# Group products ahead of a convolution chunk that is split in thirds, and filtered rows loaded one chunk at a time

**Trace summary.** One profiled execution on the slowest core, in us unless ns is written; L12 is line 12 of the kernel. 1 busy time (PEld: TensorE's weight loads), 2 busy tenths in 40 slices (PEclk: granted clock), 3 DMA queues, 4 the chain that ended last, 5 costly groups with the idle time before them and its releaser, 6 DMA issues.

```text
span 4128.1 us, 151185 instructions
## 1 busy us (share of the span) xinstructions
PE 3416.2 (83%) x60162; PEld 2476.8 (60%) x60162; DVE 2872.2 (70%) x4489; ACT 2195.2 (53%) x2845; POOL 884.0 (21%) x484
## 2 busy tenths in 40 slices
PE   2888969889797987969879698897978879799895
PEld 1665656656565665656656566565666657568561
DVE  6656848677584876948778486785958759486663
ACT  1335646455563655646556464554646556465655
POOL 0312313122130321202113031221312213022210
PEclk9998989999898999989999899998989989899996
DMA  9959789887888979879898898888989798796767
GB/s 223 223 129 227 215 207 250 214 231 217 208 239 198 248 193 224 230 198 245 210 227 225 200 245 205 224 221 201 250 206 235 202 221 239 197 257 188 192 175 208
DMA packets 401352, 892.52 MB, mean 216 GB/s; under 512 B 78660, under 2 KB 202692, under 8 KB 396996
## 3 DMA queue, kind: packets, MB, share of 16 engines
q1 hardware_dynamic: 235140, 532.37, 51.6%
q10 hardware_dynamic: 165440, 349.67, 31.2%
HBM read 569.77 MB, written 311.95 MB: 214 GB/s over the span
## 4 chain that ended last, share of the span: by engine, by line
PE 48%; DMA 21%; issue 13%; DVE 7%; SPq 4%; ACT 3%; ACTq 2%; POOL 0%; DVEq 0%; POOLq 0%
PE ps L578 36%; DMA x<-s_x_split 7%; PE ps L600 6%; DMA planes<-s_x_split 4%; DMA s_dw_out<-work 4%; DMA gt<-in_x 3%; PE ps L670 3%; PE ps L672 2%; DMA x<-s_dw_out 2%; DVE x L836 2%; DVE st L707 1%; DVE work L825 1%; DMA xt<-in_x 1%; SPq L232 1%; SPq L241 1%
## 5 line engine op out<-in xcount | busy, mean ns | idle before, releaser
L578 PE MATMUL ps<-zh,wt 64*64 64x448 f16 (+1 forms) x34560 | 1952.8, 343 | 138.8 <-issue 95.8
L578 PEld LDWEIGHTS ps<-zh,wt 64*64 64x64 f16 x34560 | 1242.9, 108 | 698.6 <-issue 343.8
L378 POOL TENSOR_TENSOR zl<-z,zh 128x896 f16<-128x896 f32 x448 | 866.9, 1935 | 2789.0 <-ACT z L412 2783.6
L578 PE MATMUL ps<-zl,wt 64*64 64x448 f16 (+1 forms) x17280 | 1165.8, 340 | 8.7 <-issue 8.5
L578 PEld LDWEIGHTS ps<-zl,wt 64*64 64x64 f16 x17280 | 668.7, 108 | 208.4 <-issue 23.9
L409 ACT ACTIVATE zh<-xt,v 128x896 f16<-128x896 f32 x448 | 509.3, 1137 | 446.6 <-PE ps L578 221.4
L600 PE MATMUL ps<-x,w1n 64*64 64x448 f32 x3584 | 516.7, 605 | 274.9 <-DMA x<-s_dw_out 146.7
L836 DVE SCALAR_TENSOR_TENSOR x<-ps,v,xt 64x448 f32<-64x448 f32 x896 | 611.5, 683 | 13.4
L844 DVE BATCH_NORM_STATS2 st<-x 128x6 f32<-128x448 f32 x896 | 516.5, 618 | 15.5
L825 DVE SCALAR_TENSOR_TENSOR gt<-gt,v,x 128x896 f32<-128x896 f32 x224 | 332.1, 1482 | 262.2 <-ACT gt L442 200.1
L825 DVE SCALAR_TENSOR_TENSOR work<-work,v,x 128x896 f32<-128x896 f32 x224 | 336.7, 1503 | 249.5 <-DMA x<-s_x_split 234.0
(11 more groups left out here) (96 smaller groups left out, 2107.1 us busy)
## 6 DMA issues: line engine op xcount, KB each, us to landing
xt<-in_x SPq DMA_DIRECT2D x454, 224.0 KB, 5.6
xt<-in_x ACTq DMA_DIRECT2D x442, 224.0 KB, 4.5
xs<-in_x SPq DMA_DIRECT2D x244, 224.0 KB, 6.3
planes<-s_x_split SPq DMA_DIRECT2D x256, 196.0 KB, 6.1
s_dw_out<-work ACTq DMA_DIRECT2D x256, 196.0 KB, 3.5
x<-s_dw_out SPq DMA_DIRECT2D x224, 224.0 KB, 5.7
x<-s_x_split SPq DMA_DIRECT2D x896, 56.0 KB, 3.6
out_y<-gt ACTq DMA_DIRECT2D x224, 224.0 KB, 4.7
```

The costliest lines, as they stand in the source:

```text
L378: nc.gpsimd.tensor_tensor(zl[:, ring(c), 1:W + 1], z32[:, c % 2], zh[:, ring(c), 1:W + 1], ALU.subtract).then_inc(zl_done, 1)
L578: ins = nc.tensor.matmul(ps[tile_of(h, g), conv_bank(c) + g, e * W:(e + nr) * W], wt[halves[h], hl, 3 * ky + kx, :], zz[halves[h], row:row ...
```

**Timings so far.**

| | before |
|---|---|
| median of 3 runs | 4113.12 us |
| profiled execution, its own time | 4129.97 us |
| its span | 4128.1 us |
| granted TensorE clock, mean | 0.925 |
| TensorE products (PE) busy | 3416.2 us, 83% |
| VectorE (DVE) busy | 2872.2 us, 70% |
| ScalarE (ACT) busy | 2195.2 us, 53% |
| GpSimd (POOL) busy | 884.0 us, 21% |
| DMA, mean | 216 GB/s |
| chain that ended last | PE 48%, DMA 21%, issue 13%, DVE 7%, SPq 4%, ACT 3% |

**Reference program.**

```python
x = x + conv3x3(gn(x), weight masked by output and input channel) + bias   # gn: 32 groups of 2 channels
y = gn(x)
x1, x2 = y[:, :16], y[:, 16:]
x1 = dwconv(dwconv(x1, w_1xk, b_1xk), w_kx1, b_kx1)     # 31 taps along a row, then 31 along a column
out = gelu(einsum("bchw,oc->bohw", concat(x1, x2), w1) + b1)   # exact gelu
x = x + out
```

**Modification.** The two group products move ahead of chunk 1, and the chunk is cut in three parts by kernel row: two parts stand between the group products and the two products that spread the scale, and the third behind these. The filtered rows are loaded chunk by chunk: 5 chunks in `between`, then chunk j+5 at step j of `phase`, on 7 semaphores in turn. The body of `conv_part` is that of the former `conv_chunk`.

```diff
-    DG = 4
+    DR = 7
...
-        d_in = [sem(f"d_in{k}") for k in range(CH // DG)]
+        d_in = [sem(f"d_in{k}") for k in range(DR)]
...
-            def load_d(q):
-                k = DG * BL
+            def load_d(j):
                 for h in range(2):
-                    r = HH * h + k * q
-                    sp.dma_start(x1[C * h:C * h + SPLIT, k * q:k * q + k, :], d_dram[:, r:r + k, :]
-                                 ).then_inc(d_in[q], 16)
+                    r = HH * h + BL * j
+                    sp.dma_start(x1[C * h:C * h + SPLIT, BL * j:BL * j + BL, :], d_dram[:, r:r + BL, :]
+                                 ).then_inc(d_in[j % DR], 16)
...
                         store(sp, n, j, 0)
-                        if j % DG == 0 and j // DG + 2 < CH // DG:
-                            load_d(j // DG + 2)
+                        if j + 5 < CH:
+                            load_d(j + 5)
...
-                for q in range(2):
-                    load_d(q)
+                for j in range(5):
+                    load_d(j)
...
+            def conv_part(m, c, q, late):
...
             def conv_chunk(m, c):
...
+                for q in range(3):
+                    conv_part(m, c, q, late)
...
             def mix_chunk(n, j):
                 at = turn(mixes, NI * CH + 1)
-                pe.wait_ge(d_in[j // DG], 32 * (n + 1))
+                pe.wait_ge(d_in[j % DR], 32 * (CH // DR * n + j // DR + 1))
...
             def between(n, conv, stats):
-                if conv:
-                    conv_chunk(n + 1, 1)
                 group(g2_step, G2_STEPS * n + 2, g2_mm, 2, mv[:, 1, 0:1])
                 group(g2_step, G2_STEPS * n + 5, g2_mm, 3, col(VE2))
-
+                late = []
+                if conv:
+                    for q in range(2):
+                        conv_part(n + 1, 1, q, late)
                 pe.wait_ge(g2_step, G2_STEPS * n + 13)
                 nc.tensor.matmul(ps[:, 7, 8:8 + 2 * SPLIT], ones[:], bcin[:], start=True, stop=True
                                  ).then_inc(g2_mm, 1)
                 for half in halves:
                     ins = nc.tensor.matmul(ps[half, 7, 4:5], w1s[half, :], v[half, SH2:SH2 + 1], start=True, stop=True)
                 ins.then_inc(g2_mm, 1)
+                if conv:
+                    conv_part(n + 1, 1, 2, late)
```

More of the change, by code:

```diff
@@ L43, in conv_preact_kernel @@
     PAIRS = SPLIT // 2
-    DG = 4
-    assert 2 * C == P and H == W and CH % 4 == 0 and CH % XS == 0 and CH % DG == 0 and SB % 4 == 0 and SA0 % 4 == 0
+    DR = 7
+    assert 2 * C == P and H == W and CH % 4 == 0 and CH % XS == 0 and CH % DR == 0 and SB % 4 == 0 and SA0 % 4 == 0
     assert SUMS + PAIRS + 2 < CH - 1 and CH - SB <= 18 and CH - SA0 <= 20
@@ L550, in pieces @@
                 return got
-            def conv_chunk(m, c):
[L556 to L564, removed]
-                late = []
[L566 to L589, removed]
@@ new lines, in conv_part @@
+            def conv_part(m, c, q, late):
+                big = m * CH + c
+                if q == 0:
+                    at = turn(convs, NI * CH + EV0)
+                    pe.wait_ge(zh_done, big + 1)
+                    pe.wait_ge(zl_done, big + 1 + ZL0)
+                    if c in (0, CH - 1):
+                        pe.wait_ge(edge_zl[c == 0], m + 1)
+                    wait_turn(evac_done, at, convs)
+                if q == 2 and c < CH - 1:
+                    at = turn(tails, NI * CH + ZL0 + 2)
+                    pe.wait_ge(zh_done, big + 2)
+                    wait_turn(zl_done, at, tails, 2 if c == CH - 2 else 1)
+                ky = ((1, 0, 2) if c % 4 == 0 else (0, 1, 2))[q]
+                for t, (hl, zz, ee) in enumerate(((0, zh, eh), (1, zh, eh), (0, zl, el))):
+                    for kx in range(3):
+                        for h, g in TILES:
+                            for edge, row, nr, e in pieces(c, h, g, ky):
+                                if edge:
+                                    late.append((hl, ee, ky, kx, h, g, e))
+                                    continue
+                                ins = nc.tensor.matmul(
+                                    ps[tile_of(h, g), conv_bank(c) + g, e * W:(e + nr) * W],
+                                    wt[halves[h], hl, 3 * ky + kx, :], zz[halves[h], row:row + nr, kx:kx + W],
+                                    start=(q == 0 and t == 0 and kx == 0), stop=(q == 2 and t == 2 and kx == 2),
+                                    skip_group_check=True)
+                if ky == 0:
+                    ins.then_inc(conv_top, 1)
+                if q == 2:
+                    for hl, ee, ky, kx, h, g, e in late:
+                        ins = nc.tensor.matmul(ps[tile_of(h, g), conv_bank(c) + g, e * W:(e + 1) * W],
+                                               wt[halves[h], hl, 3 * ky + kx, :], ee[halves[h], kx:kx + W],
+                                               start=False, stop=True, skip_group_check=True)
+                    ins.then_inc(conv_done, 1)
```

**Forecast.** The prediction took TensorE's convolution to set the mixing stage's pace, with gains only at the two joints: 18 us plus 34 us, together 52 us, so 4113 becomes about 4061 us, range 4022 to 4098.

**After the run.** Faster: a run takes 2.9% less time than it did.

The changed kernel takes 3996.24 us (median of 4 runs, 3988.76 to 4011.46), the kernel before beside it 4116.94 us: a ratio of 0.9707, 95% interval 0.9679 to 0.9735.

What follows compares the result with a forecast made beforehand.

Steps and rivals of the forecast that it cites:

- is bound by TensorE: In the long mixing stage TensorE's convolution sets the pace, so an earlier start is kept; no gain inside was forecast.
- First joint: At the second norm: group products almost 5 us earlier, scale some 4 us earlier, then the first plane's transfer limits; 18 us.
- the term of 1.2 us an image: At the second norm: gain left once the first plane's transfer ends last, between 0.8 and 2 us, at 15 joints: 18 us.
- Second joint: At the start of the mix: single-chunk load lands after 3.6 us instead of 5.7; 2.1 us an image, 34 us in 16.
- Later chunks should not be waited for: In the mix: later chunks of filtered rows, requested about three steps ahead, should cost TensorE no wait.
- The strongest way to the other side: In SyncE's queue: 672 more transfers take some 330 us; a third delaying restores and input loads gives about 4170 us; slower: 0.05.

**Why the prediction was right about the direction and wrong about the size.**

**The main cause.** TensorE waits less at the two joints of each image, the places between the stage that mixes and convolves and the stage that filters. With the new order alone the kernel took 0.9874 of the time before (52 us less), with the single-chunk loads alone 0.9814 (77 us less), with both 0.9707 (121 us less). In the traces of the two kernels the first joint, from the second norm's statistics to the first filter product, fell from 15.09 to 12.67 us, and the wait from the first load of filtered rows to the first mix product from 5.88 to 2.55 us. 15 times 2.42 and 16 times 3.3 is 89 us of the 121. With the joints sized like this and the 8 us that the last image lost, the forecast would have been about 4032 us, inside its own range of 4022 to 4098. What took the time below the range is the rest, a gain inside the stages that the prediction put at nothing; of the mixing stage it said only that it "is bound by TensorE". The cause of the rest stays open.

**First joint: right in kind, half in size.** The prediction said that the group products would come some 5 us earlier, that the scale for the planes would be ready 4 us earlier, and that the first plane's transfer would then be what ends last. All three hold in kind: the group product came 7.1 us earlier on average, the median time from the statistics to the scale fell from 13.1 to 8.9 us, and the first normalization starts within 0.03 us (median) of the plane's landing. The step that failed is the term of 1.2 us an image: the stretch shrank by 2.4 us, and by 2.2 to 3.4 us in the seven other kernels that had the new order. There were two faults in it. It was read from one joint, the shortest of the 15: there the group product began 5.0 us after the statistics, where the median was 7.9. At that joint TensorE ran the chunk ahead of the product at a granted clock of 1.00; at 10 of the 15 it was 0.64 to 0.76 on average, and the chunk took 7.0 to 8.2 us instead of 5.8. And the landing was not read but put together from the median landing of all planes, 6.1 us, which at that joint gave 0.8 us to gain. The first plane of that joint had landed 4.5 us after its issue, 2.4 us before ScalarE began. This second fault is the one that counts: the 2.4 us of that very joint are what the stretch shrank by. Over the 15 images the plane was there at a median 11.8 us after the statistics and the normalization began at 14.5, so about 2.8 us stood open.

**Second joint: right in kind, two thirds of the size.** The prediction gave the single-chunk load the landing of another transfer of its size, 3.6 us, and so 2.1 us of gain. The two halves of the first chunk landed 1.9 to 2.1 us after their issue, where the second half of the four-chunk load, the later one, took a median 5.4, and the gain was 3.3 us. The 3.6 us is a median over the whole kernel, and most of these transfers lie in the mixing stage, where the DMA engines were busy for 0.85 to 0.89 of the time; in the 2 us after the issue at the joint the changed kernel had them busy for 0.21 to 0.24. 16 times 3.3 is 53 us, not 34.

**"Later chunks should not be waited for": true for 15 images, false for the last.** The last image has no convolution to cover the loads: one chunk a step made TensorE wait 22 times (30.6 us) for filtered rows there, and the stretch from its first mix to the end went from 84.3 to 92.6 us.

**The number of chunks ahead of the mix was not seen at all.** The kernel before requested eight chunks ahead of the mix, the change five. Two kernels with the new order and single first chunks, but eight chunks ahead, both took 0.9805 of the time before (intervals of 0.006 either way); two with five ahead, and the same grouping by four in the stage, took 0.9705 and 0.9719 (0.004 and 0.005 either way). VectorE's first addition needs the first restore, a transfer that brings rows of the first 16 channels back and is issued after these loads. With eight ahead it landed 7.9 and 9.3 us after the first mix product, with five 4.5, when ScalarE's result, which the addition needs as well, comes at 5.3. So the convolution resumes 1.9 us later, 28 us in 15 images. The kernel before, which also requests eight and whose mix starts 3.3 us later, doesn't show it. By the ratios about 1% of the gain of 2.9% hangs on the five, with an uncertainty of some 0.7%.

**Inside the mixing stage: what was not forecast, and is not settled.** In the two traces the mixing stage is 2.5 us an image shorter, and TensorE's stops inside a group of products, where no wait of the program stands and the next instructions had not arrived (3.4 us an image before; that the instructions were late is inferred from the packets that fetched them), are gone. It is tempting to make these the cause. But loading four chunks in one transfer brought the stops back (4.0 us an image) and the kernel still took 0.9719 (0.9672 to 0.9767); four single chunks in a row had no stops, 4.1 us an image of waits for VectorE, and took 0.9705. The stops change the name of a wait and not, within some 0.7%, the time. What the remaining 32 us of the 121 consist of stays open. In the two traces they are a net: 37 us less in this stage and 7 in the filter stage, 8 more in the last image and 6 more before the first joint. But one kernel differs by as much between executions, and only one of each has a trace: the kernel with four single chunks in a row took 4040.78 us in its profiled execution and 4004.59 us in another, which would be 2.4 us an image if it all lay in this stage.

**The strongest way to the other side did not come.** The prediction's fear was that 672 added transfers would fill SyncE's queue and delay restores and input loads, for a time near 4170 us. SyncE's queue did enter the chain of waits, at 21% instead of 4%, and TensorE's waits for VectorE in the mixing stage rose from 1.3 to 2.5 us an image, but the 15 images with a convolution still became 8.7 us shorter each.

**What to carry to other kernels.**

Read a joint that recurs at every one of its occurrences, or at least at the median one, with the granted clock beside it, and read at that place when the transfer landed: a median over the whole kernel mixes a full queue with an empty one, and here it was off by 1.6 us in 3.6. When many small loads replace few large ones, count how many are requested ahead of the first consumer, since what is queued behind them waits too. A kind of wait that vanishes from the profile is a gain only when the time goes with it: put it back alone and time that.

**What the runs showed of the hardware.**

- TensorE can stand still inside a group of products with no wait of the program: the kernel before has 48 such stops in its mixing stages, each ending 2.3 to 3.0 us after the start of a 16384 B packet of the queue called "instruction". The Trainium skill, page "Runtime: NRT & Kernel Launch", section "Instruction fetch mechanics", says that a sequencer fetches its program in blocks of 16 KiB through a DMA queue of its own and that the cost of passing from block to block is mostly hidden. The traces agree on the block (508 packets of 16384 B on q8) and on "mostly": stops of 0.05 to 0.22 us an image in the kernels without large loads into `x1`, 2.9 to 4.0 in the four kernels with them.
- In the mixing stage a packet of 14336 B took a median 1.16 us when 16 of them filled 16 partitions of `x1` (kernel before; 1.13 and 1.15 in two others), and 0.65 us from DRAM to DRAM, issued at the same steps. Only the former came with the stops. Why they take nearly twice as long was not tried.
- 56 KB into 16 partitions landed after 1.9 to 2.1 us at the joint, with the DMA engines busy for 0.21 to 0.24 of the next 2 us (changed kernel), and after a median 3.8 us in the mixing stage, with them busy for 0.85 to 0.89 (the restores of both kernels).
- The granted clock moves short stretches: the same 108 products took 5.8 us at a granted clock of 1.00 and 8.2 us at a mean of 0.64 (the levels are 0.5 and 1), at two joints of the kernel before.
